# Second attention written out step by step, its routing spread over more steps, filler rows stored by the sync engine

## The chip, the cores and the metric

One core of one Trainium2 chip. The metric is the device time of one execution in microseconds; the kernel before takes 2431.48 us, the median of 3 runs (2429.46 to 2439.01).

## The reference, cut to what matters

Two transformer layers run over 16 sequences of 512 tokens of 128 features, all in float32. The first is a small attention within each token and a mixture of eight linear experts. The second is what the change touches: a causal attention of 16 heads over each sequence, a projection with a residual and a layer norm, then a mixture of eight experts of which each token takes the two whose centroids are farthest.

```
y = einsum('bnd,hde->bhne', x, Wkqv) + bkqv        # 16 heads; k, q of 128, v of 8
A = softmax(where(mask, einsum('bhnd,bhmd->bhnm', q, k) / sqrt(128), -inf))
x = layernorm(x + (A v) @ Wp + bp)
dist = sqrt(max(|x|^2 + |c|^2 - 2 x c, 1e-12));  w, sel = top_k(dist, 2);  w = softmax(w)
x = layernorm(x + sum_e we[e] * ((silu(x Wg + bg) * (x W1 + b1)) @ W2 + b2))
```

## The kernel before, in words

The program has four stages one after the other, with a barrier of all engines between them: `layer0`, `attention1`, `experts1` and `combine1`. The change lies in `attention1` alone, and in the barrier that ends it.

`attention1` takes the sequences as NG = 16 batches, and each batch as H = 16 steps, one head each; step k is batch b = k // 16, head h = k % 16. The work of a head is spread over three steps, so that the engines overlap. In step k TensorE makes the scores of head k in three pieces (L1126), turns the exponentials (L1143) and multiplies the values (L1157) of head k - 1, and makes the queries of head k + 1 (L1117). ScalarE copies the queries (L1258), takes the exponentials (L1268) and makes the leading half of the turned ones (`leadT`, L1277); DVE masks, finds maxima (L1333), makes the rest (`restT`, L1343), and finishes `sa` of head k - 2 (L1354 to L1369). GpSimd (POOL) copies the head's weights to `m_head` (L977, `load_head`) and splits its values in three parts (L989 to L996, `split_values`). A semaphore between each pair says how far the other is. The queries of head k + 1 wait for `m_head` of head k + 1; POOL's `split_values` for a head waits until TensorE is through the values two heads before.

Routing a batch g is spread over the steps of the next batch: function `route(g, h)` of each engine is called in step h. TensorE turns `sa` at step 2, projects at 3 and 6, and at step 11 `count`s (L1219 to L1229): from the picked experts of the 512 tokens, `picked`, it sums how many tokens before each one go to the same expert. DVE finds the two experts in steps 9 to 11 (`pick`, ending with L1465) and in step 12 the places in the experts' lists (`find_places`, ending with `slot_idx`, L1488). POOL adds the bias at step 2, inverts the norms at 5 and 8, makes the rows at 10, and writes them to the lists in DRAM by eight indirect transfers of 128 rows each (`scatter`, L1047 to L1054): three at step 13, three at 14, two at 15. ScalarE's `norm3` (L1301) of the next batch waits at step 5 until all eight have landed. In each of POOL's steps the order is `load_head`, `route`, `split_values`.

The order of the steps is set by `steps` (L865 to L887): batches 0 and 1 are written out, batches 2 to 14 are one loop of all engines with register arithmetic for addresses and semaphore counts, and batch 15 and the end are written out again. The routing of the last batch runs after the last head with nothing beside it. At the end DVE makes `pad_place` and `pad_idx` from `base`, the end of each expert's list, and then the table of tiles; POOL writes 128 filler rows behind each list by eight more indirect transfers (L1090), waits for all to land (L1094), and the barrier (L905) follows. SP copies each batch's rows to `x_all` (`keep_x3`, L921), and loads the experts' weights between.

Of the kernel before, what the change touches and what calls it, by code (L numbers as in the profile page):

```python
# [26 lines left out]
P = 128  # L27
# [714 lines left out]
def attention1(nc, sh, wqT, wkT, bq, wp, wpT, bp, bv1, cT, keep, routing, expert_loads):  # L742
# [19 lines left out]
    with ExitStack() as ctx:  # L762
# [52 lines left out]
        before16, ones16 = sb("before16", [P, P], BF16), sb("ones16", [P, P], BF16)  # L815
        list_base, base, place_in_tile = sb("list_base", [P, E]), sb("base", [P, E]), sb("place_in_tile", [P, 1])
        place, masked = sb("place", [P, B * E]), sb("masked", [P, 2 * B * E])
# [3 lines left out]
        filler = sb("filler", [P, ROW])  # L821
        pad_place, pad_idx = sb("pad_place", [P, E]), sb("pad_idx", [P, E], U32)
        t_f, t_i = sb("t_f", [1, 5 * E]), sb("t_i", [1, 2 * E], I32)
# [17 lines left out]
        INVERSE, PICK, PLACE = 8, 2 * B + 4, 4  # L841
        CONSTS = 10

# [21 lines left out]
        def steps(step, route):  # L865


            def one(b, h):
                k = H * b + h
                step(b, h, k + 1 < NK, 1 <= k <= NK, k < NK, k >= 2)  # L870
            def run(eng):
                for b in range(2):
                    for h in range(H):
                        one(b, h)
                        if b:
                            route(b - 1, h)
                with eng.Fori(2, NG - 1) as b:
                    for h in range(H):
                        step(b, h, True, True, True, True)
                        route(b - 1, h)  # L880
                for h in range(H):
                    one(NG - 1, h)
                    route(NG - 2, h)
                one(NG, 0)
                one(NG, 1)
                for h in range(2, H):
                    route(NG - 1, h)  # L887
            return run
# [16 lines left out]
        with nc.Block() as block:  # L905

            @block.sync
            def _(sp):
# [12 lines left out]
                def keep_x3(g):  # L921
                    wait_alone(sp, normed, B * (g + 1), sp_passed)
                    sp.dma_start(x_all[:, bass.ds(g * S, S)].rearrange("p (i d) -> p i d", d=P),
                                 by_tile(rows[0], ROW)[:, :, 0:P]).then_inc(x3_kept, 16)
                keep_x3(0)
                with sp.Fori(1, LOADED) as g:
                    keep_x3(g)
# [3 lines left out]
                for g in range(LOADED, NG):  # L931
                    keep_x3(g)
                sp.wait_ge(filler_stored, 16 * E)
                sp.wait_ge(experts_in, 16 * len(expert_loads))
# [3 lines left out]
            def _(pool):  # L938
# [6 lines left out]
                pool.iota(iota[:, :], pattern=[[0, 2 * B], [1, E]], base=0, channel_multiplier=0,  # L945
                          allow_small_or_imprecise_dtypes=True).then_inc(r_made, 1)
                pool.iota(place_in_tile[:, :], pattern=[[0, 1]], base=0, channel_multiplier=1,
                          allow_small_or_imprecise_dtypes=True).then_inc(r_made, 1)
# [107 lines left out]
                def step(b, h, nxt, last, this, older):  # L1056
                    if nxt:
                        load_head(*before(b, h, -1))
                    if this and not (isinstance(b, int) and b == 0):
                        route(b - 1, h)  # L1060
                    if nxt:
                        split_values(*before(b, h, -1))

                def route(g, h):
                    if h == 2:
                        bias_x2T(g)
                    if h == 5:
                        inverse(g, 0)
                    if h == 8:
                        inverse(g, 1)  # L1070
                    if h == 10:
                        make_rows(g)
                        keep_tops(g)
                    if h == 13:
                        scatter(g, range(0, 3))
                    if h == 14:
                        scatter(g, range(3, 6))
                    if h == 15:
                        scatter(g, range(6, 8))

                def route_alone(g, h):
                    if isinstance(g, int) and g == NG - 1:
                        route(g, h)
# [3 lines left out]

                pool.wait_ge(pads_ready, 2)
                for e in range(E):
                    pool.indirect_dma_start(  # L1090
                        out=rows_dram[:, :], out_offset=bass.IndirectOffsetOnAxis(ap=pad_idx[:, e:e + 1], axis=0),
                        in_=filler[:, :], in_offset=None).then_inc(pads_scattered, 16)
                pool.wait_ge(scattered, 16 * 2 * B * NG)
                pool.wait_ge(pads_scattered, 16 * E)  # L1094

            @block.tensor
            def _(pe):
# [65 lines left out]
                def step(b, h, nxt, last, this, older):  # L1163
                    last_step = before(b, h, 1)
                    if this:
                        scores(b, h, 3)
                    if this and h == 2 and not (isinstance(b, int) and b == 0):
                        turn_sa(b - 1)
                    if last:
                        turn(*last_step, 1)  # L1170
                    if this:
                        scores(b, h, 2)
                    if last:
                        turn(*last_step, 2)
                    if nxt:
                        queries(*before(b, h, -1))
                    if this:
                        scores(b, h, 1)
                        turn(b, h, 0)
                    if last:  # L1180
                        weighted_values(*last_step)
                    if isinstance(b, int) and (b, h) == (0, 1):
                        centroid_sums()
                    if isinstance(b, int) and (b, h) == (0, 3):
                        centroids_by_value()
# [45 lines left out]
                def route(g, h):  # L1231
                    if h == 2 and isinstance(g, int) and g == NG - 1:
                        turn_sa(g)
                    if h == 3:
                        project(g, 0)
                    if h == 6:
                        project(g, 1)
                    if h == 11:
                        count(g)
# [84 lines left out]
            def _(dve):  # L1324
# [48 lines left out]
                def step(b, h, nxt, last, this, older):  # L1373
# [16 lines left out]
                    if this:  # L1390
                        mask_and_max(b, h, 2)
                        mask_and_max(b, h, 1)
                        mask_and_max(b, h, 0)
                    if isinstance(b, int) and (b, h) == (0, 2):
                        sums_of_centroids()
                    if isinstance(b, int) and (b, h) == (0, 4):
                        keep_wc()
# [92 lines left out]
                def route(g, h):  # L1490
# [13 lines left out]
                    if h == 11:  # L1504
                        pick(g)
                    if h == 12:
                        find_places(g)
# [6 lines left out]
                dve.wait_ge(place_step, PLACE * NG)  # L1514
                dve.tensor_scalar(pad_place[:, :], base[:, :], place_in_tile[:, :], None, ALU.add)\
                    .then_inc(pads_ready, 1)
                dve.wait_ge(pads_ready, 1)
                dve.tensor_copy(pad_idx[:, :], pad_place[:, :]).then_inc(pads_ready, 1)

# [522 lines left out]
```

## Time and profile before

| what | us |
| --- | --- |
| median of 3 runs | 2431.48 |
| lowest, highest | 2429.46, 2439.01 |
| the profiled execution, its time | 2438.87 |
| the profiled execution, its span | 2437.1 |

The span runs from the first to the last instruction; the execution's own time is 1.8 us longer. TensorE's matmuls are busy for 2148.5 us of the span (88%), DVE 1816.9 (75%), ScalarE 1577.1 (65%), POOL 1090.5 (45%). Such shares are averages over stages with different limits. In the names below PE is TensorE's matmul, PEld its weight load, ACT ScalarE, POOL GpSimd, SP the sync engine; a small q behind an engine's name is its sequencer. Where idle time stands in square brackets, the name behind the arrow is what ended it, and "issue" means that the engine waited for nothing that the profile shows. Instructions that only wait, branch or issue are not counted as busy.

### The profile page before, as it was taken

The page shows a single profiled execution, that of the slowest core. Times are in us where ns is not written, and L with a number is a line of the kernel's source. Part 1 is how long each engine was busy: PE and PEld are TensorE (multiplying, and loading weights), DVE is VectorE, ACT ScalarE, POOL GpSimd, SP SyncE. Part 2 cuts the span into 40 slices and gives each one's busy share as a digit, 9 for nine tenths or more (in the row PEclk, how much of TensorE's full clock was granted, in tenths as well). Part 3 has the DMA queues.
Part 4 walks back from the last instruction along what each step waited for, and adds up shares of the span by engine and source line. Part 5 has one row for each costly group of instructions (what it writes and reads, how often), then busy time and mean ns, then how long its engine had stood idle before and what let it go on. Part 6 is the DMA issues. An engine that isn't in the chain of part 4 may idle for free. (4 is left out here: it accounts for less than half of the span.)

```text
span 2437.1 us, 65692 instructions
## 1 busy us (share of the span) xinstructions
PE 2148.5 (88%) x16512; PEld 1601.3 (66%) x16513; DVE 1816.9 (75%) x6004; ACT 1577.1 (65%) x4002; POOL 1090.5 (45%) x2301
## 2 busy tenths in 40 slices
PE   5999999997899999999999999999999974999960
PEld 3776777765676666666666666666666654999950
DVE  6788888882588877877787787787778764666658
ACT  2555555554587777777777777777777753666664
POOL 5666676663124334333433333343333434555542
PEclk9899999998899999999999999999999987999985
DMA  1000000000100000000000000001100001221125
GB/s 34 20 20 26 24 21 26 19 24 20 36 2 15 6 10 14 8 10 10 14 5 9 14 6 8 14 11 55 39 14 5 10 19 45 58 58 55 55 68 173
DMA packets 79511, 65.69 MB, mean 27 GB/s; under 512 B 10220, under 2 KB 74360, under 8 KB 78858
## 3 DMA queue, kind: packets, MB, share of 16 engines
q1 hardware_dynamic: 70652, 46.75, 6.5%
q0 software_dynamic: 8704, 17.39, 2.2%
q14 instruction: 121, 0.99, 0.1%
q8 instruction: 34, 0.56, 0.1%
HBM read 33.61 MB, written 22.62 MB: 23 GB/s over the span
## 5 line engine op out<-in xcount | busy, mean ns | idle before, releaser
L1343 DVE SCALAR_TENSOR_TENSOR restT<-ps_t,leadT 128x512 f16<-128x512 f32 (+1 forms) x768 | 458.6, 597 | 167.3 <-ACT leadT L1277 108.2
L1277 ACT ACTIVATE leadT<-ps_t 128x512 f16<-128x512 f32 (+1 forms) x768 | 403.2, 525 | 177.5 <-PE ps_t L1143 175.8
L1126 PE MATMUL ps_s<-xT_all,qm 128*128 (+2 forms) x1024 | 490.1, 561 | 2.1 <-ACT qm L1258 0.8
L1143 PEld LDWEIGHTS ps_t<-ident,p 128*128 128x128 f32 x2560 | 316.4, 141 | 250.5 <-issue 167.9
L1143 PE MATMUL ps_t<-ident,p 128*128 128x128 f32 x2560 | 414.5, 276 | 23.8 <-DVE restT L1343 23.1
L1268 ACT ACTIVATE p<-ps_s,neg_max 128x512 f32<-128x512 f32 (+1 forms) x512 | 325.9, 636 | 101.8 <-DVE neg_max L1333 91.8
L989 POOL CAST v_parts<-v_all 128x36 bf16 (+1 forms) x256 | 56.7, 221 | 687.9 <-PE ps_o L1157 661.5
L1333 DVE CUSTOM_DVE_ANT_0 ps_s<-ps_s,mask 128x512 f32<-128x512 f32 (+1 forms) x512 | 320.1, 625 | 56.2 <-PE ps_s L1126 55.7
L1117 PE MATMUL ps_qm<-xT_all,m_head 128*128 (+1 forms) x512 | 267.9, 605 | 43.1 <-POOL m_head L977 42.8
L1126 PEld LDWEIGHTS ps_low<-xT_all,qm 128*128 128x128 f32 x1024 | 195.4, 191 | 136.4 <-issue 123.0
L261 POOL TENSOR_TENSOR pv_prod<-probs,kv 128x2048 f32<-128x2048 f32 x64 | 259.5, 4075 | 0.1
L1258 ACT ACTIVATE qm<-ps_qm,mb_all 128x512 f32<-128x512 f32 x256 | 176.2, 688 | 72.8 <-PE ps_qm L1117 67.8
L1126 PE MATMUL ps_low<-xT_all,qm 128*128 (+2 forms) x1024 | 209.7, 327 | 0.0
L1333 DVE CUSTOM_DVE_ANT_0 ps_low<-ps_low,mask 128x256 f32<-128x256 f32 (+1 forms) x512 | 176.9, 387 | 41.4 <-PE ps_low L1126 33.5
L1640 POOL DMA_INDIRECT results<-row_out,row_in x136 | 134.4, 989 | 159.0 <-DVE row_out L1779 118.5
L1268 ACT ACTIVATE p<-ps_low,neg_max 128x256 f32<-128x256 f32 (+1 forms) x512 | 188.4, 428 | 0.1
L1728 ACT ACTIVATE e_silu<-e_ps_g,e_wide 114x128 f32<-114x128 f32 x408 | 120.3, 366 | 72.2 <-PE e_ps_g L1680 59.1
L1157 PE MATMUL ps_o<-v_parts,leadT 128*128 128x27 bf16 x2560 | 161.5, 175 | 1.1 <-DVE restT L1343 1.0
L1157 PE MATMUL ps_o<-v_parts,restT 128*128 128x27 bf16 x2560 | 160.6, 174 | 0.0
L1126 PEld LDWEIGHTS ps_s<-xT_all,qm 128*128 128x128 f32 x1024 | 154.1, 190 | 5.9 <-issue 3.5
L502 ACT ACTIVATE gated<-ps_y,gates 128x128 f32<-128x128 f32 x512 | 142.9, 380 | 21.7 <-PE ps_y L359 17.3
L610 DVE TENSOR_TENSOR qk_prod<-ps_qkv,kv 128x2048 f32<-128x2048 f32 x64 | 143.6, 2285 | 13.9 <-ACT kv L459 13.2
(228 smaller groups left out, 4343.8 us busy)
## 6 DMA issues: line engine op xcount, KB each, us to landing
row_in<-rows_dram SPq DMA_DIRECT2D x136, 64.5 KB
y<-results SPq DMA_DIRECT2D x32, 256.0 KB, 3.2
xT<-in_xT SPq DMA_DIRECT2D x32, 128.0 KB, 2.1
xres<-in_xT SPq DMA_DIRECT2D x32, 128.0 KB, 2.1
xT_all<-x2T SPq DMA_DIRECT2D x32, 128.0 KB, 2.0
x_all<-rows SPq DMA_DIRECT2D x16, 256.0 KB, 2.6
out_x<-x SPq DMA_DIRECT2D x16, 256.0 KB, 2.2
xT_all<-in_wide SPq DMA_DIRECT2D x1, 2760.0 KB
```

The source lines that it names most:

```text
L261: pool.tensor_tensor(tile(pv_prod, a, HH * DH).rearrange("p (g h d) -> p g h d", g=H, d=DH), tile(probs, a, HH).rearrange("p (h g) -> p g ...
L502: last = act.activation(tile(gated[a], e), tile(ps_y[half], e % 4), ACT.Copy, scale=gates[:, a * E + e:a * E + e + 1])
L610: dve.tensor_tensor(tile(qk_prod, a, HH * DH).rearrange("p (h g d) -> p h g d", h=H, g=H), ps_qkv[a][:, 0:P].rearrange("p (h d) -> p h d", ...
L1117: pe.matmul(ps_qm[:, :], m_head[j][:, :], xT_all[:, bass.ds(b * S, S)], start=True, stop=True).then_inc(qm_ps, 1)
L1126: mm = pe.matmul(ps_s[n], qm[j][:, n * P:(n + 1) * P], xT_all[:, bass.ds(b * S, (n + 1) * P)], start=True, stop=True)
L1143: mm = pe.transpose(ps_t[g][:, at + n * P:at + (n + 1) * P], probs[i][:, n * P:(n + 1) * P], ident[:, :])
L1157: mm = pe.matmul(out_ps[:, i, :], part[:, at + n * P:at + (n + 1) * P], v_parts[j][:, n * PARTS * PV:(n + 1) * PARTS * PV], start=(n == 0 ...
L1258: act.activation(qm[j][:, :], ps_qm[:, :], ACT.Identity, bias=mb_all[:, h:h + 1], scale=SCALE).then_inc(qm_sb, 1)
L1268: act.activation(probs[i][:, :], ps_s[i], ACT.Exp, bias=neg_max[:, i:i + 1], scale=-1.0).then_inc(probs_ready[i], 1)
L1277: act.activation(leadT[j][g][:, :], ps_t[g][:, 0:width[g]], ACT.Copy, scale=RAISE)\
L1333: dve.tensor_tensor_reduce(out=ps_s[i], in0=ps_s[i], in1=mask[:, S - n:S], scale=-1.0, scalar=3e38, op0=ALU.add, op1=ALU.min, accum_out=ne ...
L1343: dve.scalar_tensor_tensor(out=restT[j][g][:, :], in0=ps_t[g][:, 0:width[g]], scalar=RAISE, in1=leadT[j][g][:, :], op0=ALU.mult, op1=ALU.s ...
```

## The change

`steps` loses its loop: all 16 batches are written out, with constants for addresses and counts. `route` is now called for two older batches in a step, with h from 0 to 31, so that a batch's routing can reach into the batch after the next. `count` moves from step 11 to 12, `find_places` from 12 to 13, and the scatters become two a step in steps 14, 15, 16 and 17. SP's loop over `keep_x3` is written out. The filler rows are stored by SP: DVE copies the eight list ends as integers to `pad_row`, and SP reads each into a register and issues one plain transfer of 128 rows there. `place_in_tile`, `pad_place` and `pad_idx` go.

```diff
         def steps(step, route):
-            def one(b, h):
-                k = H * b + h
-                step(b, h, k + 1 < NK, 1 <= k <= NK, k < NK, k >= 2)
             def run(eng):
-                for b in range(2):
-                    for h in range(H):
-                        one(b, h)
-                        if b:
-                            route(b - 1, h)
-                with eng.Fori(2, NG - 1) as b:
-                    for h in range(H):
-                        step(b, h, True, True, True, True)
-                        route(b - 1, h)
+                for k in range(NK + 2):
+                    step(k // H, k % H, k + 1 < NK, 1 <= k <= NK, k < NK, k >= 2)
+                    for older in (1, 2):
+                        g = k // H - older
+                        if 0 <= g and k < NK:
+                            route(g, k % H + H * (older - 1))
                 for h in range(H):
-                    one(NG - 1, h)
-                    route(NG - 2, h)
-                one(NG, 0)
-                one(NG, 1)
-                for h in range(2, H):
+                    route(NG - 2, h + H)
+                for h in range(2 * H):
                     route(NG - 1, h)
...
                 for g in range(LOADED, NG):
                     keep_x3(g)
+                sp.wait_ge(pads_ready, 1)
+                for e in range(E):
+                    row = sp.value_load(pad_row[0:1, e:e + 1], min_val=0, max_val=E * LIST)
+                    sp.dma_start(rows_dram[bass.ds(row, P), :], filler[:, :]).then_inc(pads_scattered, 16)
+                sp.wait_ge(pads_scattered, 16 * E)
...
                     if nxt:
                         load_head(*before(b, h, -1))
-                    if this and not (isinstance(b, int) and b == 0):
-                        route(b - 1, h)
+                    for older_by in (1, 2):
+                        if this and b >= older_by:
+                            route(b - older_by, h + H * (older_by - 1))
...
-                    if h == 13:
-                        scatter(g, range(0, 3))
-                    if h == 14:
-                        scatter(g, range(3, 6))
-                    if h == 15:
-                        scatter(g, range(6, 8))
+                    if 14 <= h < 18:
+                        scatter(g, range(2 * (h - 14), 2 * (h - 13)))
...
-                pool.wait_ge(pads_ready, 2)
-                for e in range(E):
-                    pool.indirect_dma_start(
-                        out=rows_dram[:, :], out_offset=bass.IndirectOffsetOnAxis(ap=pad_idx[:, e:e + 1], axis=0),
-                        in_=filler[:, :], in_offset=None).then_inc(pads_scattered, 16)
                 pool.wait_ge(scattered, 16 * 2 * B * NG)
-                pool.wait_ge(pads_scattered, 16 * E)
...
-                    if h == 11:
+                    if h == 12:
                         count(g)
...
-                    if h == 12:
+                    if h == 13:
                         find_places(g)
...
                 dve.wait_ge(place_step, PLACE * NG)
-                dve.tensor_scalar(pad_place[:, :], base[:, :], place_in_tile[:, :], None, ALU.add)\
-                    .then_inc(pads_ready, 1)
-                dve.wait_ge(pads_ready, 1)
-                dve.tensor_copy(pad_idx[:, :], pad_place[:, :]).then_inc(pads_ready, 1)
+                dve.tensor_copy(pad_row[:, :], base[0:1, :]).then_inc(pads_ready, 1)
```

## Rows read from the trace of the kernel before

**Rows 1.** Busy time by stretch: PE, PEld, DVE, ACT, POOL; granted clock, DMA share, GB/s.

```profile
640.00:718.00 78.00, 78.00 (x658) 55.06 (x658) 67.54 (x235) 62.88 (x132) 20.57 (x85) 1.00 0.01 2
718.00:802.00 84.00, 80.05 (x678) 56.25 (x677) 68.06 (x257) 63.77 (x135) 33.08 (x110) 1.00 0.04 11
1994.00:2037.00 43.00, 5.54 (x35) 4.59 (x34) 13.88 (x51) 2.20 (x5) 20.75 (x36) 0.52 0.09 31
```

**Rows 2.** One line's instructions in four stretches: count, durations, first and last start.

```profile
L1369 DVE TENSOR_TENSOR sa<-out_sum,recip x16: 179/181/182, 642.8 to 713.5; 128x32 f32<-128x32 f32 x16
...
L1299 ACT COPY saT<-ps_r x2: 605/605/605, 721.5 to 805.2; 128x512 f32<-128x512 f32 x2
...
L1299 ACT COPY saT<-ps_r x13: 602/604/605, 805.2 to 1836.8; 128x512 f32<-128x512 f32 x13
...
L1299 ACT COPY saT<-ps_r x2: 602/604/605, 1836.8 to 1921.0; 128x512 f32<-128x512 f32 x2
```

**Rows 3.** Timeline of DVE just after the loop's jump: start, length, idle before.

```profile
962.24 0.69 DVE L1343 SCALAR_TENSOR_TENSOR restT<-ps_t,leadT 128x512 f16<-128x512 f32 x1 [2.74 <-issue]
```

**Rows 4.** DVE's waits from 802 to 1925 us: total, times, longest.

```profile
DVE restT L1343 <- issue: 35.7, 26, 3.0
```

**Rows 5.** Timeline of TensorE's matmuls in several stretches of attention.

```profile
758.07 1.02 PE L1117 MATMUL ps_qm<-xT_all,m_head 128*128 128x512 f32 x2
...
766.47 0.18 PE L1227 MATMUL ps_r<-picked,before 128*128 128x8 bf16 x1 [0.93 <-DVE picked L1465]
...
780.28 1.12 PE L1117 MATMUL ps_qm<-xT_all,m_head 128*128 128x512 f32 x2 [1.21 <-POOL m_head L977]
...
786.73 1.13 PE L1117 MATMUL ps_qm<-xT_all,m_head 128*128 128x512 f32 x2 [1.48 <-POOL m_head L977]
791.87 1.12 PE L1117 MATMUL ps_qm<-xT_all,m_head 128*128 x2 [0.17 <-POOL m_head L977]
...
962.99 0.44 PE L1143 MATMUL ps_t<-ident,p 128*128 128x128 f32 x2 [1.19 <-DVE restT L1343]
...
1981.51 1.93 PE L1117 MATMUL ps_qm<-xT_all,m_head 128*128 128x512 f32 x2 [2.62 <-POOL m_head L977]
```

**Rows 6.** Timeline of POOL in batch 1 and near the end of batch 15.

```profile
757.41 0.29 POOL L977 COPY m_head<-m_all 128x128 f32<-128x128 f32 x1
...
774.14 1.25 POOL L1052 DMA_INDIRECT rows_dram<-rows,slot_idx  x1 [0.60 <-issue]
...
785.07 0.22 POOL L989 CAST v_parts<-v_all 128x36 bf16<-128x36 f32 x1 [0.87 <-remote]
...
790.13 0.22 POOL L989 CAST v_parts<-v_all 128x36 bf16<-128x36 f32 x1 [0.76 <-PE ps_o L1157]
...
1977.60 0.97 POOL L1052 DMA_INDIRECT rows_dram<-rows,slot_idx  x1 [3.14 <-issue]
```

**Rows 7.** Timeline of POOL from the last scatter over the filler rows to the next stage.

```profile
2022.40 0.96 POOL L1052 DMA_INDIRECT rows_dram<-rows,slot_idx  x1 [0.30 <-issue]
2023.66 0.96 POOL L1090 DMA_INDIRECT rows_dram<-filler,pad_idx  x1 [0.31 <-issue]
...
2032.52 0.96 POOL L1090 DMA_INDIRECT rows_dram<-filler,pad_idx  x1 [0.30 <-issue]
2037.25 0.10 POOL L1656 MEMSET half<- 128x8 f32 x1 [3.77 <-POOLq L905]
```

**Rows 8.** Timeline of SP at the start of the next stage: eight loads, merged.

```profile
2038.33 8.44 SPq L1627 DMA_DIRECT2D row_in<-rows_dram  x8
```

**Rows 9.** DMA issues of the page: engine, count, KB each, us from issue to landing.

```profile
rows_dram<-filler SPq DMA_DIRECT2D x8, 64.5 KB, 4.8
...
rows_dram<-filler,pad_idx POOLq DMA_INDIRECT x8, 2.3
```

**Rows 10.** DMA queues of the page that bring code: packets, MB, share of 16 engines.

```profile
q14 instruction: 121, 0.99, 0.1%
q8 instruction: 34, 0.56, 0.1%
```

More of the change, by code:

```diff
@@ L815, in attention1 @@
         before16, ones16 = sb("before16", [P, P], BF16), sb("ones16", [P, P], BF16)
-        list_base, base, place_in_tile = sb("list_base", [P, E]), sb("base", [P, E]), sb("place_in_tile", [P, 1])
+        list_base, base = sb("list_base", [P, E]), sb("base", [P, E])
         place, masked = sb("place", [P, B * E]), sb("masked", [P, 2 * B * E])
@@ L821, in attention1 @@
         filler = sb("filler", [P, ROW])
-        pad_place, pad_idx = sb("pad_place", [P, E]), sb("pad_idx", [P, E], U32)
+        pad_row = sb("pad_row", [1, E], I32)
         t_f, t_i = sb("t_f", [1, 5 * E]), sb("t_i", [1, 2 * E], I32)
@@ L841, in attention1 @@
         INVERSE, PICK, PLACE = 8, 2 * B + 4, 4
-        CONSTS = 10
+        CONSTS = 9
         LOADED = 12
@@ L924, in keep_x3 @@
                                  by_tile(rows[0], ROW)[:, :, 0:P]).then_inc(x3_kept, 16)
-                keep_x3(0)
-                with sp.Fori(1, LOADED) as g:
+                for g in range(LOADED):
                     keep_x3(g)
@@ L945, in _ @@
                 pool.iota(iota[:, :], pattern=[[0, 2 * B], [1, E]], base=0, channel_multiplier=0,
-                          allow_small_or_imprecise_dtypes=True).then_inc(r_made, 1)
-                pool.iota(place_in_tile[:, :], pattern=[[0, 1]], base=0, channel_multiplier=1,
                           allow_small_or_imprecise_dtypes=True).then_inc(r_made, 1)
@@ L1073, in route @@
                         keep_tops(g)
-                    if h == 13:
-                        scatter(g, range(0, 3))
-                    if h == 14:
-                        scatter(g, range(3, 6))
-                    if h == 15:
-                        scatter(g, range(6, 8))
+                    if 14 <= h < 18:
+                        scatter(g, range(2 * (h - 14), 2 * (h - 13)))
                 def route_alone(g, h):
-                    if isinstance(g, int) and g == NG - 1:
+                    if g == NG - 1 or (g == NG - 2 and h >= H):
                         route(g, h)
@@ L1166, in step @@
                         scores(b, h, 3)
-                    if this and h == 2 and not (isinstance(b, int) and b == 0):
+                    if this and h == 2 and b > 0:
                         turn_sa(b - 1)
@@ L1181, in step @@
                         weighted_values(*last_step)
-                    if isinstance(b, int) and (b, h) == (0, 1):
+                    if (b, h) == (0, 1):
                         centroid_sums()
-                    if isinstance(b, int) and (b, h) == (0, 3):
+                    if (b, h) == (0, 3):
                         centroids_by_value()
@@ L1231, in route @@
                 def route(g, h):
-                    if h == 2 and isinstance(g, int) and g == NG - 1:
+                    if h == 2 and g == NG - 1:
                         turn_sa(g)
@@ L1393, in step @@
                         mask_and_max(b, h, 0)
-                    if isinstance(b, int) and (b, h) == (0, 2):
+                    if (b, h) == (0, 2):
                         sums_of_centroids()
-                    if isinstance(b, int) and (b, h) == (0, 4):
+                    if (b, h) == (0, 4):
                         keep_wc()
```

## The prediction

> **What bounds the kernel now.** I read the stage table first [rows 1]. Between 640 and 718 us, the first batch of the second attention, TensorE is busy for all of its 78.00 us at the full granted clock; DVE has 67.54 and POOL 20.57. In the next batch, which also routes the batch before it, TensorE is busy 80.05 of 84.00. So attention is bound by TensorE, and only what makes TensorE idle counts there. After it, 1994 to 2037 us, TensorE has 5.54 us of work in 43.00: there a chain over POOL and DVE sets the time.
>
> Next come the lengths [rows 2]. In batch 0 a head step takes (713.5 − 642.8) / 15 = 4.71 us. From one turn of `sa` to the next pass 83.7 us in batch 1, which is written out already, (1836.8 − 805.2) / 12 = 85.97 us in each interval that ends in a jump back, and 84.2 us in the last pass of the loop, which does not jump back. Sixteen plain steps are 75.4, so routing costs 8.3 us a batch, and the jump 2.3 more.
>
> Then I looked for what ends TensorE's waits. At the jump: DVE's `restT` starts after 2.74 us in which it waited for nothing that the profile shows [rows 3], 26 such waits sum to 35.7 us over the loop [rows 4], and TensorE stands 1.19 us for that `restT` (962.99) [rows 5]. In every batch: `count` waits 0.93 us for `picked` (766.47), and the next queries wait 1.21, 1.48 and 0.17 us for POOL's `m_head` (780.28, 786.73, 791.87), 2.86 us together [rows 5]. POOL is late because three scatters, three and two lie between one `m_head` and the next [rows 6].
>
> **Part by part; durations and sum are those of the profiled execution, 2438.87 us, 7.4 above the median of the runs, 2431.48; the gain is taken off the median.**
>
> Attention written out. The work of a step stays; jumps and register arithmetic go. The price of the jump is the difference of intervals: 12 × (85.97 − 83.7) = 27.2, and 0.5 from the last pass. Nothing else is gained by it, since the steps of batch 0 and 1 already run as the changed kernel will. What is added is code to be brought: the three batches that are written out now show what it costs. TensorE in batch 0 has no gap to speak of [rows 1], so there it costs nothing. But POOL once, between two scatters of the last batch, waited 3.14 us for nothing that the profile shows (1977.60) [rows 6]; I take this as code that came late after leaving the loop. Bounds: nothing at best; at worst such a stop again and again on POOL. POOL shows one in three written-out batches, and it hurts only in steps with scatters, because elsewhere POOL idles for (78.00 − 20.57) / 16 = 3.6 us of each step [rows 1]. I take nothing in the sum and keep one stop per batch for the range: the one stop cost TensorE 2.62 us of idle time (1981.51) [rows 5], times 14 is 37.
>
> On this the Trainium skill has a rule (Runtime: NRT & Kernel Launch, section Instruction fetch mechanics): the sequencer fetches the next block while it runs the current one, so that crossing a block is mostly hidden, while a taken branch out of the window stalls. By that rule the written-out code costs nothing and the sum stands; the rows of batch 0 and of the jump agree, the row at 1977.60 does not.
>
> `count` from step 11 to 12. The matrix work of `count` is the same; what goes is the wait of 0.93 us, because `picked` is then a whole step old. `find_places` on DVE moves with it from 12 to 13, still one step behind `count`, and `slots_ready` still comes one step before the first scatter. Late next is DVE, whose step 11 stays long; it hides behind TensorE's step unless `restT` becomes late. From 0 to 0.93; I take 0.9, since in the other long DVE steps TensorE loses little. 14 × 0.9 = 12.6.
>
> Two scatters a step over four steps (14, 15, and 0, 1 of the next batch). The cost of a POOL step with two scatters is in the trace: from 785.07 to 790.13, 5.06 us [rows 6] against 4.71 for TensorE, so POOL stays 0.35 too slow while it scatters. In a plain step `m_head` ends at 757.41 + 0.29 = 757.70 [rows 6] and the queries start at 758.07 [rows 5]: 0.37 us of slack. A first scatter is longer, 0.60 idle and 1.25 long (774.14) against 0.30 and 0.96 in a steady run [rows 7], so up to 0.59 more. So TensorE waits about 0.5 after the first of the four steps, 0.35 after the second and the third; the fourth falls to step 2, where TensorE turns `sa` ahead of the queries, and I count it as nothing (0.35 if that cover is gone). Sum 1.2 in place of 2.86, a gain of 1.7. Bounds: all 2.86 gone; or every one of the four steps as long as the longest, 4 × (5.06 + 0.59 − 4.71) = 3.8, a loss of 0.9. I take 1.7, as the 5.06 is measured on the same instructions in written-out code. 14 × 1.7 = 23.8. The scatters end two steps later: the one who waits for them is ScalarE's `norm3` of the next batch in step 5, which overwrites `rows`. The last is issued in step 1 and lands some 2.3 us after [rows 9], with three steps, 14 us, to spare.
>
> Last batch, whose interval is not among the 14: the wait of 2.62 becomes about 0.5, `count` gives 0.9, and the matmuls behind that wait, two of which take 1.93 us there and 1.12 at 780.28 [rows 5], give back some 1.5 (0.8 in that row; the rest is an estimate for those that follow). Together 4.5. Against it, four scatters of batch 14 now stand in POOL's queue before the last `bias_x2T`: 4 × 1.27 = 5.1 us, while TensorE still works off the last step and its values, above 4.71 us. Between nothing and 5.1; I take 0.3, as the two are nearly equal.
>
> Filler rows. POOL's eight indirect transfers go: from 2023.66 to the end of the last, 2033.48, and the step between them; 2033.48 − (2022.40 + 0.96) = 10.1 us [rows 7]. POOL's way out stays as long: 3.77 us until its next instruction. SP issues eight plain transfers in their place, each with a register load: the same work takes 8.44 us in the next stage [rows 8]. SP's queue holds nothing else by then but waits: its last `keep_x3` stands before them, and needs only the rows that the scatters need too. SP can begin when `base` is final, about with the first scatter, 2022.40 − 7 × 1.27 = 2013.5, and is done by 2022; the transfers land 2.3 us (indirect) to 4.8 us (plain) after [rows 9], by 2024.2 to 2026.7, and POOL leaves at 2023.36 + 3.77 = 2027.1. So SP is hidden by POOL; were it over 0.4 us later at the worse price it would show. The table on DVE does not move. 10.1 − 0.3 = 9.8. One constant less at the start hides behind the loading of the weights.
>
> Sum: 27.7 + 12.6 + 23.8 + 4.5 + 9.8 = 78.4. From 2438.87 this leaves 2360.5; from the median **2353**.
>
> **Rivals.** (a) POOL's code comes late in the scattering steps. For: the row at 1977.60. Against: batch 0 and 1 show none. One stop a batch, 14 × 2.62 = 37 more: 2390; one in two batches: 2372. (b) Two scatters gain nothing, because POOL's four steps are all over TensorE's: the term of 23.8 becomes 14 × −0.9 = −13: 2390. For: 5.06 is above 4.71 already. Against: it needs the longest scatter each time. (c) Slower: the code of DVE, which at the jump lacks it for 2.74 us [rows 3], comes late in straight code too. Today 34 + 121 packets of code, 1.55 MB, are brought in the whole run [rows 10]; written out, attention's code is brought for every batch. It decides at about two such stops a batch: 78 / 16 = 4.9 us a batch eats the whole gain; at three stops, 3 × 2.74 × 16 = 132, the time is 2485. Against: batch 0 and 1 have no such wait, and TensorE's step there is the shortest of all. (d) The change doesn't do what it says: if `count` and the scatters still wait as now, only the jump, the last batch and the filler rows are left, 42: 2389.
>
> **How the numbers follow.** Forecast 0.78, (a) 0.11 most of it at the smaller price, (b) 0.05, (c) 0.03, (d) 0.03. The forecast's own ends: if routing leaves TensorE no wait at all, another 1.2 a batch, 17 us: 2336; if a scattering step costs 0.3 more in each of four and `count` gives half, 14 × 1.65 = 23: 2376. The range is 2336 to 2378, which leaves out most of (a) at its full price and (b) to (d). Half a per cent is 12 us, about what a measurement of this kernel can tell from no change. Slower by that is (c); same needs (a) and (b) together or half of (c).
>
> **What would show it.** In the changed kernel the interval between two turns of `sa` should be 81.1 us in all batches; no wait of `restT` on nothing of over 1 us; no wait of `count` for `picked`; waits of queries for `m_head` of 1.2 us a batch, in three steps; from the start of the last scatter to POOL's next stage 4.7 us in place of 14.85 [rows 7]. The code packets of queue q8, 0.56 MB / 34 = 16 KB each, should rise several times over their 34 [rows 10]. Wrong it is if POOL or DVE show waits on nothing of 2 to 4 us within a batch, or if SP's pads land after POOL is out.

## The result and the profile after

The changed kernel takes **2347.31 us**, the median of 10 runs (2345.27 to 2355.5), beside 2431.26 of the kernel before on the same chips (10 runs, 2427.87 to 2443.13): a ratio of 0.9656, 95% interval 0.9638 to 0.9674, 84 us less where 78 were forecast. The profiled execution took 2350.83 us, its span is 2349.0, 88 less than that of before. 3.8 of these 88 are there before attention's first `sa` already (639.1 in place of 642.8), in stages that the change does not touch; that place shifts by a few us from one trace to the next in all the kernels below. Line numbers are those of each run's own kernel: `restT` is L1343 before and L1327 in the changed kernel.

The stage table of the changed kernel, for the same three stretches as [rows 1]:

```profile
636.00:714.00 78.00, 78.00 (x658) 55.19 (x658) 67.86 (x235) 62.77 (x131) 20.38 (x86) 1.00 0.01 2
714.00:794.00 80.00, 79.63 (x675) 55.94 (x674) 67.52 (x256) 63.32 (x134) 32.25 (x109) 1.00 0.04 12
1909.00:1942.00 33.00, 5.98 (x34) 4.88 (x34) 13.54 (x50) 2.20 (x5) 13.02 (x30) 0.50 0.13 40
```

A batch with routing takes 80 us in place of 84, TensorE is busy for 79.63 of them, and the stretch between attention and the experts is 33 us in place of 43. The copies `saT` in three stretches, to be set beside [rows 2]:

```profile
L1283 ACT COPY saT<-ps_r x1: 605/605/605, 717.7 to 717.7; 128x512 f32<-128x512 f32 x1
...
L1283 ACT COPY saT<-ps_r x13: 602/605/605, 797.7 to 1756.9; 128x512 f32<-128x512 f32 x13
...
L1283 ACT COPY saT<-ps_r x2: 585/594/602, 1837.0 to 1911.2; 128x512 f32<-128x512 f32 x2
```

(1756.9 − 797.7) / 12 = 79.93 us an interval, between 79.7 and 80.4 in every batch; before it was 85.97. The prediction said 81.1. The last interval, 1911.2 − 1837.0 = 74.2, is hardly shorter than before, where `saT` came last at 1995.5, 74.5 after the copy before it. What is left of the waits from 716 to 1900 us, in us, times, and the longest, beside [rows 4] and the waits in [rows 5]:

```profile
PE ps_t L1127 <- DVE restT L1327: 4.6, 21, 0.5
PE ps_qm L1101 <- POOL m_head L970: 0.7, 2, 0.4
...
DVE restT L1327 <- issue: 5.1, 29, 0.3
```

No wait of `restT` on nothing is over 0.3 us; `count` waits for nothing; and the queries waited 0.7 us for `m_head` in all batches together, not 1.2 in each. POOL's steps with two scatters, and the first scatters of the last batch, beside [rows 6]:

```profile
787.42 0.22 POOL L982 CAST v_parts<-v_all 128x36 bf16<-128x36 f32 x1 [0.72 <-PE ps_o L1141]
...
792.50 0.22 POOL L982 CAST v_parts<-v_all 128x36 bf16<-128x36 f32 x1 [0.78 <-PE ps_o L1141]
...
1893.58 1.09 POOL L1045 DMA_INDIRECT rows_dram<-rows,slot_idx  x1 [0.44 <-issue]
1897.88 0.97 POOL L1045 DMA_INDIRECT rows_dram<-rows,slot_idx  x1 [3.21 <-issue]
...
1937.62 0.96 POOL L1045 DMA_INDIRECT rows_dram<-rows,slot_idx  x1 [0.30 <-issue]
1941.78 0.10 POOL L1635 MEMSET half<- 128x8 f32 x1 [3.21 <-POOLq L896]
```

The step is 5.08 us long, and 0.78 of it is POOL waiting for TensorE: POOL has time to spare. The stop of 3 us is there again, behind the first scatter of the last batch. From the last scatter's start to POOL's next stage it is 4.16 us (14.85 in [rows 7]). SP's eight filler transfers, against [rows 8], lie beside the scatters and end where the last one starts:

```profile
1928.81 8.91 SPq L926 DMA_DIRECT2D rows_dram<-filler  x8
```

The queues that bring code, for [rows 10]. Packets of q8 rose from 34 to 104:

```profile
q8 instruction: 104, 1.70, 0.3%
q14 instruction: 129, 1.06, 0.2%
```

**A loss that nobody had forecast** is in the stage that the change does not touch. The turns of rows at the head of each tile of the experts, first and last start:

```profile
L1671 PE MATMUL e_ps_x<-ident,row_in x136: 274/274/474, 2040.2 to 2349.9; 128*128 128x128 f32 x136
```

in the kernel before, 309.7 us; and in the changed one, 317.2:

```profile
L1650 PE MATMUL e_ps_x<-ident,row_in x136: 274/274/477, 1944.4 to 2261.6; 128*128 128x128 f32 x136
```

The account of the trace: the 14 intervals took 1921.0 − 721.5 = 1199.5 us and now take 1837.0 − 717.7 = 1119.3, a gain of 80.2; the last interval gives 0.3, the filler rows 10.7, the experts take back 7.5. Together 83.7, beside 84.0 of the medians.

### The profile page after: what moved, and what is told of

Its sections match the earlier page's. It is cut to its first block and busy times, and to the rows that moved or that the text cites. A ratio compares the mean times of both kernels' runs of the same rounds, so it can differ in the third digit from the quotient of the medians.

```text
span 2349.0 us, 63240 instructions
## 1 busy us (share of the span) xinstructions
PE 2134.1 (91%) x16512; PEld 1595.7 (68%) x16513; DVE 1820.9 (78%) x6003; ACT 1571.5 (67%) x4002; POOL 1079.5 (46%) x2292
## 3 DMA queue, kind: packets, MB, share of 16 engines
q14 instruction: 129, 1.06, 0.2%
## 5 line engine op out<-in xcount | busy, mean ns | idle before, releaser
L1327 DVE SCALAR_TENSOR_TENSOR restT<-ps_t,leadT 128x512 f16<-128x512 f32 (+1 forms) x768 | 459.1, 598 | 130.6 <-ACT leadT L1261 96.3
L1110 PE MATMUL ps_s<-xT_all,qm 128*128 128x512 f32 (+1 forms) x1024 | 489.8, 560 | 0.8 <-ACT qm L1242 0.8
L982 POOL CAST v_parts<-v_all 128x36 bf16<-128x36 f32 x256 | 57.2, 224 | 614.0 <-PE ps_o L1141 614.0
L1101 PE MATMUL ps_qm<-xT_all,m_head 128*128 128x512 f32 x512 | 267.5, 604 | 2.0 <-POOL m_head L970 0.7
L1110 PE MATMUL ps_low<-xT_all,qm 128*128 128x256 f32 (+1 forms) x1024 | 209.0, 327 | 0.0
L1317 DVE CUSTOM_DVE_ANT_0 ps_low<-ps_low,mask 128x256 f32<-128x256 f32 (+1 forms) x512 | 177.1, 387 | 21.4 <-PE ps_low L1110 12.6
```

The lines of the kernel that those rows point to most:

```text
L1101: pe.matmul(ps_qm[:, :], m_head[j][:, :], xT_all[:, bass.ds(b * S, S)], start=True, stop=True).then_inc(qm_ps, 1)
L1110: mm = pe.matmul(ps_s[n], qm[j][:, n * P:(n + 1) * P], xT_all[:, bass.ds(b * S, (n + 1) * P)], start=True, stop=True)
L1317: dve.tensor_tensor_reduce(out=ps_s[i], in0=ps_s[i], in1=mask[:, S - n:S], scale=-1.0, scalar=3e38, op0=ALU.add, op1=ALU.min, accum_out=ne ...
L1327: dve.scalar_tensor_tensor(out=restT[j][g][:, :], in0=ps_t[g][:, 0:width[g]], scalar=RAISE, in1=leadT[j][g][:, :], op0=ALU.mult, op1=ALU.s ...
```

## The experiments

Twelve kernels. An interval is that between two `saT`, the experts the time between the first and last turn of rows; "one" marks a single execution. For the kernels with a loop (before, e1, e7) the interval is that of the passes which end in a jump.

| kernel | us | ratio to before | interval | experts |
| --- | --- | --- | --- | --- |
| before | 2431.26 | 1 | 85.97 | 309.7 |
| changed | 2347.31 | 0.9656 (0.9638 to 0.9674) | 79.93 | 317.2 |
| e1 loop kept | 2420.13 | 0.9942 (0.9924 to 0.9960) | 87.35 | 309.0 |
| e2 written out alone | 2409.48 | 0.9913 (0.9887 to 0.9940) | 83.56 | 316.3 |
| e3 count early | 2364.28 | 0.9714 (0.9692 to 0.9737) | 81.16 | 317.9 |
| e4 scatters three | 2383.08 | 0.9804 (0.9775 to 0.9834) | 82.72 | 315.3 |
| e5 fillers on POOL | 2355.81 | 0.9686 (0.9661 to 0.9711) | 79.92 | 315.8 |
| e6 code shifted | 2358.45 | 0.9695 (0.9669 to 0.9721) | | 309.4 |
| e7 loop shifted | 2359.96 | 0.9718 (0.9677 to 0.9759) | 81.91 | 309.4 |
| e8 early transfers | 2362.26, one | | | 315.5 |
| e9 two engines shifted | 2341.00 | 0.9612 (0.9583 to 0.9641) | | 309.7 |
| e10 ScalarE shifted | 2346.33, one | | | 317.0 |
| e11 DVE shifted | 2343.72, one | | | 309.9 |
| e12 scatters again | 2347.51, one | | | 311.3 |

**e2: the loop written out alone.**

```diff
-                with eng.Fori(2, NG - 1) as b:
...
+                for k in range(NK + 2):
+                    b, h = k // H, k % H
+                    step(b, h, k + 1 < NK, 1 <= k <= NK, k < NK, k >= 2)
+                    if b and k < NK:
+                        route(b - 1, h)
```

> The kernel before with nothing changed but that attention's steps and the copies of rows are written out; count at step 11, three, three and two scatters in steps 13 to 15, filler rows from POOL. If the terms add: 27.7 us off the kernel before, 2431 - 28 = 2403, intervals of 83.7 us in all batches. If the waits of routing grow or shrink when the loop goes: the interval differs from 83.7. If the untouched experts stage is slower only where code is written out, its eight tiles take 18.85 us here too, in place of 18.4, and the time is 2410.

The copies `saT` of e2 from the second on:

```profile
L1285 ACT COPY saT<-ps_r x13: 604/606/608, 795.1 to 1797.8; 128x512 f32<-128x512 f32 x13
```

(1797.8 − 795.1) / 12 = 83.56, as the one written-out interval of before had it (83.7): 12 × (85.97 − 83.56) = 28.9 us, where the sum had 27.2. Of that, 6.6 go again in the experts (316.3 against 309.7), so that the time is 2409, as the last case of the expectation had it. The term of the jump holds. The longest wait on nothing in e2 from 711 to 1880 us is one of POOL's:

```profile
POOL rows_dram L1038 <- issue: 39.7, 112, 0.7
```

The rule of the Trainium skill that the prediction leaned on (Runtime: NRT & Kernel Launch, section Instruction fetch mechanics), that crossing a block of straight code is mostly hidden, agrees: q8 brings 104 packets here and q14 130, and in those batches no engine stands longer than this 0.7 us.

**e3: `count` back at step 11, `find_places` at 12.**

```diff
-                    if h == 12:
+                    if h == 11:
                         count(g)
...
-                    if h == 13:
+                    if h == 12:
                         find_places(g)
```

> The changed kernel with count back at step 11 and find_places at step 12, the rest as changed. If the count term stands: TensorE waits some 0.9 us for picked in every batch, 15 x 0.9 = 13 to 14 us more, 2361. If DVE's lateness there is taken up elsewhere in the step: no difference, 2347.

Waits of TensorE from 714 to 1860 us in e3, and its copies `saT`:

```profile
PE ps_r L1211 <- DVE picked L1449: 12.9, 14, 0.9
PE ps_qm L1101 <- POOL m_head L970: 1.0, 3, 0.4
```

```profile
L1283 ACT COPY saT<-ps_r x13: 602/603/604, 797.9 to 1771.8; 128x512 f32<-128x512 f32 x13
```

The wait is back, 0.92 in each of 14 batches, and the interval is 81.16, 1.23 longer than the changed kernel's: the term of 0.9 holds and was a little small. The time is 17.0 us more, where 13 to 14 were expected.

**e4: three, three and two scatters a step.**

```diff
-                    if 14 <= h < 18:
-                        scatter(g, range(2 * (h - 14), 2 * (h - 13)))
+                    if 14 <= h < 17:
+                        scatter(g, range(3 * (h - 14), min(3 * (h - 13), 8)))
```

> The changed kernel with the scatters of a batch as three, three and two again, in steps 14, 15 and 0 of the next batch, the rest as changed. If two scatters a step cost TensorE next to nothing (waits for m_head of 0.1 to 0.4 us a batch in the changed kernel's trace), all of the 2.86 us a batch comes back: 14 x 2.7 = 38 us more, 2385. If the prediction's 1.7 us a batch was the right size: 24 us more, 2371. If the gain came from something else: no difference.

TensorE's wait for `m_head` in e4, and its `saT`:

```profile
PE ps_qm L1101 <- POOL m_head L970: 35.8, 29, 1.7
```

```profile
L1283 ACT COPY saT<-ps_r x13: 602/606/608, 798.3 to 1790.9; 128x512 f32<-128x512 f32 x13
```

35.8 us of waits are back where the changed kernel had 0.7, the interval is 2.79 longer, the time 36 us. The first expectation holds: the whole of the 2.86 us a batch is gone by two scatters a step, not 1.7 of it.

**e5: the filler rows on POOL again,** as eight indirect transfers after the last scatter, as in the kernel before, and SP's part taken out:

```diff
-                for e in range(E):
-                    row = sp.value_load(pad_row[0:1, e:e + 1], min_val=0, max_val=E * LIST)
-                    sp.dma_start(rows_dram[bass.ds(row, P), :], filler[:, :]).then_inc(pads_scattered, 16)
...
+                pool.wait_ge(pads_ready, 2)
+                for e in range(E):
+                    pool.indirect_dma_start(
```

> The changed kernel with the filler rows back on POOL as eight indirect transfers after the last scatter. If the term stands: last scatter to POOL's next stage 14.3 us in place of 4.2, 10 us more, 2357. If SP's transfers only moved the wait to SP's way into the experts stage: under 5 us more.

POOL at the end of attention in e5:

```profile
1941.09 0.96 POOL L1043 DMA_INDIRECT rows_dram<-rows,slot_idx  x1 [0.30 <-issue]
1942.35 0.96 POOL L1078 DMA_INDIRECT rows_dram<-filler,pad_idx  x1 [0.30 <-issue]
...
1951.18 0.96 POOL L1078 DMA_INDIRECT rows_dram<-filler,pad_idx  x1 [0.30 <-issue]
1955.90 0.11 POOL L1642 MEMSET half<- 128x8 f32 x1 [3.77 <-POOLq L897]
```

1955.90 − 1941.09 = 14.8 us in place of 4.16: 10.6 in the trace. Between the medians it is 8.5, where the experts of e5 are 1.4 us shorter (315.8 against 317.2). The term holds in the trace; the two kernels' intervals of the ratio overlap.

**e1: the loop kept in the changed kernel.** Count, scatters and filler rows as changed; batches 3 to 14 in a loop.

```diff
+                with eng.Fori(3, NG - 1) as b:
+                    for h in range(H):
+                        step(b, h, True, True, True, True)
+                        for older in (1, 2):
+                            route(b - older, h + H * (older - 1))
```

> The changed kernel with the loop put back (batches 0 to 2 and the last written out, batches 3 to 14 in a loop of 12 passes with 11 jumps); count, scatters and filler rows as in the changed kernel. If the jump cost 2.3 us a pass as the intervals of the kernel before had it, whatever the routing does: 11 x 2.3 + 0.5 = 25 to 26 us more than the changed kernel's 2347, 2373, with waits of restT of over 2 us after each jump. If part of that price belonged to the routing that was late in step 15 (three and two scatters close to the jump) and not to the jump: under 15 us more. If the stop of POOL for nothing near the end of attention comes from leaving the loop it is there with the loop and its place moves with the loop's end; if it comes from the end of the stage's code, it stands at the same instructions as in the changed kernel.

It is 73 us slower than the changed kernel, not 26, and neither half of the expectation has that. POOL after a jump in e1, and waits in the passes, 875 to 1840 us:

```profile
1037.62 0.29 POOL L982 COPY m_head<-m_all 128x128 f32<-128x128 f32 x1 [5.29 <-issue]
```

```profile
POOL m_head L982 <- issue: 55.1, 11, 5.3
PE ps_qm L1113 <- POOL m_head L982: 40.1, 11, 4.0
DVE restT L1339 <- issue: 31.8, 16, 3.0
```

At each of 11 jumps now POOL too stands for 5 us and waits for nothing that the profile shows, and TensorE for POOL's `m_head`. In the kernel before, DVE did so [rows 3] and POOL did not. POOL's loop has as much work a pass in both, with the scatters in other steps, and it lies elsewhere in the code. Which of the two makes the stop, e7 asks.

**e7: the same, with POOL's code moved.**

```diff
+                for _ in range(79):
+                    pool.sem_inc(spare, 1)
                 pool.wait_ge(m_sb, H // 4)
```

> The kernel with the loop kept (2420 us), with 79 instructions added on POOL at the start of attention that only count up a semaphore. POOL's loop then lies, within blocks of 8 KB, nearly as in the kernel before, where POOL has no wait at the jump; in the kernel with the loop kept it stands 5.3 us there. If the place decides: POOL's wait goes and the jump costs 2.3 us again, 11 x (7.1 - 2.3) = 53 us less, 2367. If the longer routing or the two scatters just behind the jump make it: 2420 as before.

The same view of waits in e7:

```profile
DVE restT L1342 <- issue: 29.9, 11, 2.8
...
POOL m_head L985 <- issue: 2.9, 11, 0.3
```

POOL's 55.1 us are 2.9, the interval falls from 87.35 to 81.91, the time by 60 us to 2360, with the same work in the same loop. The first expectation holds: where POOL's code lies sets what this jump costs. DVE's 2.7 us at the jump stay, and the jump costs 81.91 − 79.93 = 2.0. The pages of e1 and e7 have, of the queues that bring code:

```profile
q14 instruction: 166, 1.35, 0.2%
```

```profile
q14 instruction: 111, 0.91, 0.1%
```

q8 has 40 in both, so q14 is the queue that brings POOL's code. Those are (166 − 111) / 11 = 5 packets more a jump in e1. In the trace three packets of q14 start inside the stop of POOL shown above, at 1033.2, 1033.4 and 1036.0, and so in each of its 11 stops; in each of DVE's 12 stops in the kernel before and 11 in e7 one starts, 0.6 to 1.0 us after the stop began. So both engines stand there while code is brought. It is not the amount that costs: e7 brings 5.3 packets of q14 a pass, and the changed kernel, where no engine stands, 6.8 a batch. The Trainium skill (Runtime: NRT & Kernel Launch, section Instruction fetch mechanics) says of a taken branch whose target is not at hand that the code is fetched before the engine goes on; the stops with packets inside them, of 5 us on POOL and 2.7 on DVE, agree.

**e6, e10, e11 and e9: the code of the experts moved.** The added instructions only count up a semaphore of their own, on TensorE and ScalarE behind attention's steps and on DVE ahead of them:

```diff
                 steps(step, route)(pe)
+                for _ in range(199):
+                    pe.sem_inc(spare["pe"], 1)
...
                 steps(step, route)(act)
+                for _ in range(55):
+                    act.sem_inc(spare["act"], 1)
...
+                for _ in range(58):
+                    dve.sem_inc(spare["dve"], 1)
                 dve.wait_ge(consts_made, 1)
```

> The changed kernel with instructions added that only count up a semaphore that nobody reads: 199 on TensorE and 55 on ScalarE at the end of attention, 58 on DVE at its start, where these engines wait anyway. They move the code of the experts stage, within blocks of 16 KB (TensorE) and 8 KB (the others), to the place that it has in the kernel before. If the place of the experts' loop in its blocks makes its eight tiles 18.9 us in all four written-out kernels and 18.4 in the two with a loop: 18.4 here, 17 x 0.45 = 7 to 8 us off, 2340, the best yet. If the length of the code or the state in which attention leaves the chip makes it: 18.9 as before, 2347 to 2350.

> The changed kernel with the 55 added instructions on ScalarE alone. Eight tiles of the experts stage in 18.5 us if ScalarE's place decides, 18.9 if DVE's or TensorE's does.

> The changed kernel with the 58 added instructions on DVE alone. Eight tiles of the experts stage in 18.5 us if DVE's place decides, 18.9 if ScalarE's or TensorE's does.

> The changed kernel with the 55 added instructions on ScalarE and the 58 on DVE alone, without TensorE's 199, which took 160 ns each after the last count and held the barrier up by 16 us. If the place of ScalarE's and DVE's code makes the experts stage slower: eight tiles in 18.5 us, 7 us less than the changed kernel, 2340. If TensorE's place made it: 18.9 us as in the changed kernel, and 2347.

In e6 the experts take 309.4 us, as before the change. Its time is longer than the changed kernel's all the same, as TensorE's added instructions are dear; TensorE's first turn of rows in e6:

```profile
1965.79 0.48 PE L1657 MATMUL e_ps_x<-ident,row_in 128*128 128x128 f32 x1 [34.38 <-DMA row_in<-rows_dram]
```

It comes 21.4 us later than in the changed kernel (1944.4), 3.8 of them there at the first `saT` already (721.6 against 717.7). With ScalarE's 55 alone (e10), then with DVE's 58 alone (e11):

```profile
L1653 PE MATMUL e_ps_x<-ident,row_in x136: 274/274/476, 1939.4 to 2256.4; 128*128 128x128 f32 x136
```

```profile
L1653 PE MATMUL e_ps_x<-ident,row_in x136: 274/274/475, 1945.0 to 2254.9; 128*128 128x128 f32 x136
```

317.0 and 309.9: **DVE's place decides.** All kernels with attention written out whose experts' code on DVE was not moved have 315 to 318, the two with a loop and those that moved DVE's code 309 to 311 (e12 moved it by its added waits). From 1981 to 2248 us, most of the experts' loop, no packet of code starts in either trace, so here it is not code brought again. DVE's instructions there are no longer either (L1752, the most frequent, takes 345 ns in both); where the time goes stays open. e10 and e11 are single executions; e6 and e9, of four and five, agree with them. e9 moves DVE and ScalarE: 2341.0 us, a ratio of 0.9612, with the experts back at 309.7. It is the fastest kernel of the study by its median; its interval and the changed kernel's still touch.

**e8 and e12: the stop of POOL behind the 113th scatter.** The prediction took the wait of 3.14 us [rows 6] for code that came late after the loop. But in the traces of before, the changed kernel and e1 to e4 it stands at the same place, right behind the first scatter of batch 14, written out or looped, at other places of the code, at other times. The two kernels ask whether the number of indirect transfers sets it. In e8 POOL makes eight more, early, with filler rows; in e12 it makes the first batch's eight scatters twice.

```diff
+                    if b == 0 and 4 <= h < 4 + E:
+                        pool.wait_ge(tail_made, 1)
+                        pool.indirect_dma_start(
...
+                    if g == 0 and 18 <= h < 21:
+                        scatter_again(range(3 * (h - 18), min(3 * (h - 17), 8)))
```

> The changed kernel with the eight plain transfers of SP that fill the rows behind all lists at the start of attention made by POOL instead, one indirect transfer in each of steps 4 to 11 of the first batch. In all six traces so far POOL stops once, for 3.0 to 4.8 us, right after the 113th scatter of a run, the first of the last batch, whatever the code. If the number of indirect transfers decides: the stop comes after the 105th scatter, the first of batch 13 (counted from 0), and none after the 113th. If the place in the code or leaving the steps decides: still after the 113th. No difference in time that can be told.

> The changed kernel with the eight scatters of the first batch made a second time, with the same rows to the same places, in steps 2, 3 and 4 of the batch after the next (three, three, two). In ten traces so far POOL stops once right after the 113th scatter and once after the 113th transfer of results, however many indirect transfers of filler rows went before. If transfers of the same tensors are what counts: the stop comes after the 105th scatter besides the eight repeated ones, the first of batch 13 (counted from 0), and not in the last batch. If it hangs on the last batch itself: still after the first scatter of batch 14. Some 3 to 10 us longer for the repeated scatters.

POOL in e8, the first two scatters of batch 14:

```profile
1906.37 1.09 POOL L1043 DMA_INDIRECT rows_dram<-rows,slot_idx  x1 [0.43 <-issue]
1910.62 0.96 POOL L1043 DMA_INDIRECT rows_dram<-rows,slot_idx  x1 [3.15 <-issue]
```

and in e12, the first two of batch 15:

```profile
1928.42 1.09 POOL L1047 DMA_INDIRECT rows_dram<-rows,slot_idx  x1 [4.18 <-DVE slot_idx L1486]
1932.91 0.96 POOL L1047 DMA_INDIRECT rows_dram<-rows,slot_idx  x1 [3.41 <-issue]
```

Eight more filler transfers change nothing: against the count of all indirect transfers. Eight more scatters move the stop, but later, to the 129th scatter, and not to the 113th: against both expectations of e12. So it hangs neither on a plain count nor on batch 14. Nor is it code that comes late: in the kernel before no packet of q14 starts between 1971.4 and 1987.5 us, and the stop lies at 1974.5 to 1977.6; e1 and e7, where it is 5.03 us, have no packet of q14 in it either, though POOL's code lies elsewhere in e7. The cause is open. e12 was forecast some 3 to 10 us longer than the changed kernel and is as long (2347.51): its experts take 5.9 us less. e8 was 11 us over the changed kernel's profiled span; 12.8 of that are there at the first `saT` already (730.5 against 717.7), where its early transfers are.

## Why the prediction was right, and where not

- **The jump** was sized rightly: 27.2 forecast, 28.9 shown by e2 alone. That this price belongs to the loop itself was not true in general: in e1 the same kind of loop costs 7.4 us a pass (87.35 − 79.93), in e7 2.0. The rows of before told what that loop cost where it lay, no more.
- **`count`**: 0.9 forecast, 1.23 measured (e3).
- **Scatters**: the mechanism was right, the size was not. The term took POOL's step of 5.06 us as POOL's own work. Its own row says what it was: it ends with 0.76 us of waiting for `ps_o` of TensorE [rows 6]. POOL's part was 4.30, and TensorE's step there is not 4.71. In the changed kernel the queries of the two steps start 5.02 us apart, and neither waits:

```profile
784.06 1.12 PE L1101 MATMUL ps_qm<-xT_all,m_head 128*128 128x512 f32 x2
789.08 1.12 PE L1101 MATMUL ps_qm<-xT_all,m_head 128*128 128x512 f32 x2
```

  So POOL is not too slow by 0.35 but has 0.7 to spare, and 2.8 us a batch go instead of 1.7: some 39 us in place of 23.8.
- **Last batch**: 4.5 forecast, 0.3 measured. The waits for `m_head` and `picked` in it are gone, 3.55 us, but others stand there now:

```profile
1904.93 0.19 PE L1141 MATMUL ps_o<-v_parts,leadT 128*128 128x27 bf16 x1 [2.04 <-issue]
1910.09 1.12 PE L1190 MATMUL ps_r<-ident,sa 128*128 128x128 f32 x4 [4.46 <-DVE sa L1353]
```

  This is TensorE's timeline at the end of its last head. DVE's `out_sum`, which opens the way to `sa`, starts 3.7 us after TensorE's last product ended by the trace:

```profile
1909.32 0.27 DVE L1338 TENSOR_REDUCE out_sum<-ps_o 128x36 f32<-128x108 f32 x1 [4.01 <-remote]
```

  In e1, e2 and e7 these 3.7 us are under 0.1, in e3 and e4 about 1. In e1 and e7 the last interval is 69.3 and 68.8 us, so the forecast of this term, 74.5 − 4.5 = 70, is reached where the stops are missing. The last packet of code on either queue before 1945 us comes at 1900.9 to 1902.4, before both stops, so it is not code being brought. What makes them was not tried.
- **Filler rows**: 9.8 forecast, 10.7 in the trace; SP is hidden as worked out.
- **Not in the sum**: the experts, 7.5 us slower by the place of DVE's code. The prediction asked what it costs to bring in longer code, and not what it does to code behind it to lie elsewhere.
- **Rivals**: late code on POOL (a) or DVE (c) within a batch did not come. (b) fell with the spare 0.7 us of POOL, (d) with the waits that went. The stop near the end of attention, the one row that spoke for (a), was misread as code: it is there without a loop to leave, and in before, e1 and e7 no packet of q14 comes in during it.

The forecast of 2353 was 5.7 us too high. Too little stood in it for the scatters, 15 us, and for `count`, 4.6; too much for the last batch, 4, and nothing for the experts, 7.5. Besides, the three terms of a batch overlap: over 12 intervals they give 28.9 + 14.7 + 33.4 = 77.0 one by one (e2, e3, e4), and 12 × (85.97 − 79.93) = 72.5 together. That the sum came close owes something to misses of both signs.

## What to carry to other kernels

Before a step's length is taken as an engine's own cost, read what ended it: a wait for the engine that it is compared with means that there is room, not that it is late. A loop's jump had no fixed price here: 7.4 us or 2.0 a pass, by where POOL's code lies. So a loop should be judged after shifting the code of the engine that stops at the jump by some tens of idle instructions. A stage that a change does not touch should still be timed in the trace: here it took back 7.5 of 91 us, and in a single execution 58 idle instructions on DVE gave 7.3 back.

## What the runs showed of the hardware

- Code is brought in packets of 1.70 MB / 104 = 16 KB on q8, and 1.06 MB / 129 = 8 KB on q14. In the changed kernel from 716 to 1894 us, and in e2 from 711 to 1880, no engine stood on nothing for over 0.7 us; at a jump DVE stood 2.7 us, and POOL 5.3 us or 0.3 us with its code at another place.
- POOL stops for 3 to 5 us behind the 113th scatter, in the kernel before, the changed one and all but one of the twelve. Eight filler transfers ahead of it change nothing, eight more scatters move it to the 129th (e12). In the experts stage of before, the changed kernel, e1 and e12 a stop of 3.8 to 4.0 us stands behind the 113th transfer of `results`. The cause is open.
- Counting up a semaphore is not free on TensorE: 199 times took from 1930.9 to 1962.8 us, 160 ns each; 58 times on DVE took 5.7 us, 98 ns each.
